# Query and key parts stored once per part, stack loads with 8 KB rows, and row scores 8 slots earlier

### What is the reference?

```python
h = layernorm(x) * (1 + ca) + sa                 # shift, scale, gate from c @ wmod
x = x + ga * scan_block(h)                       # rmsnorm, W_in, tanh/sigmoid, h=(1-dt)h+dt*u, W_out
h = layernorm(x) * (1 + cb) + sb
x = x + gb * ffn(h)                              # sigmoid(xr Wr) * (relu(xk Wk)^2 Wv)
# layer 1
q, k, v = heads(h @ Wq.T), heads(h @ Wk.T), heads(h @ Wv.T)
sim = einsum('bhid,bhjd->bhij', q, k) / sqrt(8)  # causal mask
e = exp(sim - max(sim)); attn = e / (sum(e) + exp(denom_bias))
x = x + ga * (attn @ v) @ Wo.T + bo ...          # then layernorm, ffn, gate as above
```

### What was edited?

The parts are stored once each, as (half, part, channel, head pair, token); before, the key's parts were stored in six slots, with repeats made by the store. Each stack load now moves rows of 8 KB, and the key's repeats are made by the loads (six for the key where there were two). The weights' channel order is changed to match. The key's split moves up by one or two slots (T_REST_K, T_PART2_K, T_PART3_Q, T_PART3_K), so that its second part comes ahead of the next batch's tanh at slot 84. Stores and loads start at slots 82 and 84, in one block each. T_ROW goes from 106 to 98, and with it T_MAX, T_COL, T_PV and T_TURN; T_OC and what follows stay.

```diff
-LOADS = 2 * (PARTS + 1)
+LOADS = 2 * 2 * PARTS
...
-T_REST_K = 83
-T_PART2_Q = 83
-T_PART2_K = 85
-T_PART3_Q = 84
-T_PART3_K = 86
+T_REST_K = 82
+T_PART2_Q = 82
+T_PART2_K = 83
+T_PART3_Q = 83
+T_PART3_K = 84
 T_V = 90
-T_STORE_Q = 85
-T_STACK_Q = 87
-T_STORE_K = 88
-T_STACK_K = 92
+T_STORE = 82
+T_STACK = 84
 T_GATE1 = 104
-T_ROW = 106
+T_ROW = 98
 T_MAX = T_ROW + SLOTS
 T_COL = T_ROW + 2 * SLOTS
 T_PV = T_COL + SLOTS
 T_TURN = T_PV + SLOTS + 2
 T_LOAD_GB = 165
-T_OC = T_TURN + 2 * SLOTS + 5
+T_OC = 173
 T_X3 = T_OC + 7
...
-        q_dram = nc.dram_tensor("q_parts", (2, PARTS, HD, H, L), BF16).ap()
-        k_dram = nc.dram_tensor("k_parts", (2, NS, HD, H, L), BF16).ap()
+        q_dram = nc.dram_tensor("q_parts", (2, 2, PARTS, HD, H // 2, L), BF16).ap()
+        k_dram = nc.dram_tensor("k_parts", (2, 2, PARTS, HD, H // 2, L), BF16).ap()
...
-        k_stack = sb("k_stack", [P, 2, H, L], BF16)
+        k_stack = sb("k_stack", [P, 2, 2, H // 2, L], BF16)
...
-                for n, (store, stack) in enumerate(((T_STORE_Q, T_STACK_Q), (T_STORE_K, T_STACK_K))):
-                    stores = 16 * (1 + PARTS) * b + 16 * (1, 1 + PARTS)[n]
-                    if T == store:
-
-                        for done in ("part1_done", "part2_done", "part3_done"):
-                            sp.wait_ge(s[done], 2 * b + n + 1)
+                if T == T_STORE:
+
+                    for part in range(PARTS):
+                        for n, parts in enumerate((q_dram, k_dram)):
+                            sp.wait_ge(s[f"part{part + 1}_done"], 2 * b + n + 1)
                             stand_alone(sp, b)
-                    if T == store and n == 0:
-                        load(q_dram[q].rearrange("j d h l -> (d h) j l"), qk_part[:, 0], "parts_stored")
-                    elif T == store:
-                        slot = 0
-                        for part in range(PARTS):
-                            m = PARTS - part
-                            load(k_dram[q, slot:slot + m].rearrange("j d h l -> (d h) j l"),
-                                 qk_part[:, 1, part].unsqueeze(1).broadcast_to([P, m, L]), "parts_stored")
-                            slot += m
-                    if T == stack:
-                        sp.wait_ge(s["parts_stored"], stores)
-                        stand_alone(sp, b)
-                    if T == stack and n == 0:
-                        sp.wait_ge(s["stacks_loaded"], 16 * LOADS * b)
-                        stand_alone(sp, b)
-                        sp.wait_ge(s["col_ready"], floor0(NU * NG * (b - 1)))
+                            load(parts[q, :, part].rearrange("s d t l -> s (d t) l"), qk_part[:, n, part],
+                                 ("q_stored", f"k{part + 1}_stored")[n])
+                if T == T_STACK:
+                    sp.wait_ge(s["stacks_loaded"], 16 * LOADS * b)
+                    stand_alone(sp, b)
+                    sp.wait_ge(s["col_ready"], floor0(NU * NG * (b - 1)))
+                    stand_alone(sp, b)
+                    sp.wait_ge(s["q_stored"], 16 * PARTS * (b + 1))
+                    stand_alone(sp, b)
+                    for half in range(2):
+                        row = HALF * half
+                        for m in range(PARTS, 0, -1):
+                            load(q_stack[row:row + HD * m, q],
+                                 q_dram[q, half, 0:m].rearrange("j d t l -> (j d) t l"), "stacks_loaded")
+                            row += HD * m
+                    row = 0
+                    for part in range(PARTS):
+                        m = PARTS - part
+                        sp.wait_ge(s[f"k{part + 1}_stored"], 16 * (b + 1))
                         stand_alone(sp, b)
                         for half in range(2):
-                            row = HALF * half
-                            for m in range(PARTS, 0, -1):
-                                load(q_stack[row:row + HD * m, q],
-                                     q_dram[q, 0:m].rearrange("j d (t s) l -> s (j d) t l", s=2)[half],
-                                     "stacks_loaded")
-                                row += HD * m
-                    elif T == stack:
-                        for half in range(2):
-                            load(by_half(k_stack[HALF * half:HALF * (half + 1), q], half),
-                                 k_dram[q].rearrange("j d (t s) l -> s (j d) t l", s=2)[half],
+                            first = HALF * half + row
+                            load(k_stack[first:first + HD * m, q, half],
+                                 k_dram[q, half, part].unsqueeze(0).broadcast_to([m, HD, H // 2, L]),
                                  "stacks_loaded")
+                        row += HD * m
...
-            a = a.reshape(H, HD, D).transpose(1, 0, 2).reshape(D, D)
+            a = a.reshape(H // 2, 2, HD, D).transpose(1, 2, 0, 3).reshape(D, D)
```

More of the change, by code:

```diff
@@ L246, in build @@
         hc1_ps hc1_done q_ps q_full k_ps k_full v_ps v_done
-        part1_done rest_done part2_done part3_done parts_stored stacks_loaded
+        part1_done rest_done part2_done part3_done q_stored k1_stored k2_stored k3_stored stacks_loaded
         gbo_done xbo_done wog1_done wg1_done
@@ L273, in tiles @@
             return t.rearrange("p (t c) -> p t c", t=NT)
-        def by_half(t, half):
-            return t.rearrange("p (t s) l -> p s t l", s=2)[:, half]
         def group_at(T, start):
@@ L356, in _ @@
                 for half in range(2):
-                    load(by_half(k_stack[KA + PARTS * half:KA + PARTS * (half + 1), q], half),
+                    load(k_stack[KA + PARTS * half:KA + PARTS * (half + 1), q, half],
                          neg_one[:, :].unsqueeze(1).broadcast_to([PARTS, H // 2, L]), "ones_loaded")
@@ L461, in _ @@
             nc.gpsimd.memset(neg_one[:, :], -1.0).then_inc(s["k_zero"], 1)
-            nc.gpsimd.memset(k_stack[:, 1].rearrange("p h l -> p (h l)").bitcast(F32), 0.0)\
+            nc.gpsimd.memset(k_stack[:, 1].rearrange("p s t l -> p (s t l)").bitcast(F32), 0.0)\
                 .then_inc(s["k_zero"], 1)
@@ L788, in row_unit @@
                         pe.matmul(dst[HP * half:HP * (half + 1), c0:c0 + size],
-                                  q_stack[0:KA, q, t, HP * i:HP * (i + 1)], k_stack[0:KA, q, 2 * t + half, 0:size],
+                                  q_stack[0:KA, q, t, HP * i:HP * (i + 1)], k_stack[0:KA, q, half, t, 0:size],
                                   start=(n == 0), stop=False, skip_group_check=True)
@@ L803, in col_unit @@
                         pe.matmul(dst[HP * half:HP * (half + 1), c0:c0 + size],
-                                  k_stack[0:KB, q, 2 * t + half, HP * i:HP * (i + 1)], q_stack[0:KB, q, t, HP * i:L],
+                                  k_stack[0:KB, q, half, t, HP * i:HP * (i + 1)], q_stack[0:KB, q, t, HP * i:L],
                                   start=(n == 0), stop=False, skip_group_check=True)
@@ L934, in _ @@
         def _(dve):
-            nc.vector.memset(k_stack[:, 0].rearrange("p h l -> p (h l)").bitcast(F32), 0.0)\
+            nc.vector.memset(k_stack[:, 0].rearrange("p s t l -> p (s t l)").bitcast(F32), 0.0)\
                 .then_inc(s["k_zero"], 1)
```

### Where does the old version spend its time?

The page is one execution under the profiler, slowest core; times in us unless marked ns, Lnnn a source line. Parts: engine busy times, 40 slices in busy tenths (PEclk is TensorE's granted clock), DMA queues, the critical chain, the costliest instruction groups (busy, mean ns, idle before and its releaser), DMA issues.

```text
span 602.6 us, 15519 instructions
## 1 busy us (share of the span) xinstructions
PE 498.4 (83%) x5692; PEld 302.2 (50%) x5692; DVE 378.1 (63%) x1050; ACT 292.0 (48%) x523; POOL 243.5 (40%) x377
## 2 busy tenths in 40 slices
PE   6878539678888898889688989798989896899795
PEld 3657326254535454455345554555456453555464
DVE  6554452677746786688657775787487764867322
ACT  0012501164655465655475557555665583556631
POOL 4254641463445174527344544454344330310211
PEclk9899859678977799899898999899999997999999
DMA  4200170053005300540036002700170036010010
GB/s 124 71 18 0 46 146 15 9 134 65 24 19 134 59 25 11 118 101 25 3 89 138 25 2 70 156 25 2 49 153 11 3 82 127 4 26 3 2 24 17
DMA packets 40776, 32.48 MB, mean 54 GB/s; under 512 B 7157, under 2 KB 39414, under 8 KB 40702
## 3 DMA queue, kind: packets, MB, share of 16 engines
q1 hardware_dynamic: 40702, 31.49, 22.7%
HBM read 19.43 MB, written 11.56 MB: 51 GB/s over the span
## 4 chain that ended last, share of the span: by engine, by line
PE 48%; DVE 27%; issue 12%; POOL 6%; ACT 4%; SPq 1%; DMA 1%; DVEq 1%; POOLq 0%; ACTq 0%
PE row_bank L788 9%; PE pv_bank L816 8%; DVE row_max L1049 7%; PE col_bank L803 5%; DVE x_hat L1020 4%; DVE stats L1009 4%; PE front L738 4%; PE end L738 3%; PE front L732 2%; POOL rstd L474 2%; PE pv_bank L746 2%; PE end L904 2%; PE front L894 2%; PE front L898 2%; DVE mean_var L1015 2%
## 5 line engine op out<-in xcount | busy, mean ns | idle before, releaser
L1049 DVE TENSOR_REDUCE row_max<-row_bank 128x1 f32<-128x384 f32 (+3 forms) x448 | 183.7, 454 | 130.3 <-PE row_bank L776 129.8
L655 ACT ACTIVATE probs<-col_bank 128x512 f32<-128x512 f32 x288 | 167.4, 594 | 112.6 <-PE col_bank L776 108.9
L788 PE MATMUL row_bank<-k_stack,q_stack 96*64 96x512 bf16 (+7 forms) x1024 | 121.3, 309 | 39.1 <-DVE row_max L1049 32.8
L803 PE MATMUL col_bank<-q_stack,k_stack 102*64 102x512 bf16 (+7 forms) x1024 | 116.3, 298 | 8.7 <-DMA q_stack<-max_rows 5.5
L788 PEld LDWEIGHTS row_bank<-k_stack,q_stack 96*64 96x64 bf16 x1024 | 41.9, 112 | 117.6 <-DVE row_max L1049 70.5
L816 PE MATMUL pv_bank<-probs,v_aug 128*32 128x512 f32 (+7 forms) x1024 | 81.5, 426 | 0.0
L776 PE MATMUL row_bank<-mask_row,identb 128*64 128x128 bf16 (+1 forms) x576 | 64.9, 222 | 0.0
L776 PE MATMUL col_bank<-mask_col,identb 128*64 128x128 bf16 (+1 forms) x576 | 64.5, 220 | 0.0
L803 PEld LDWEIGHTS col_bank<-q_stack,k_stack 102*64 102x64 bf16 x1024 | 47.4, 115 | 21.8 <-ACT probs L655 7.3
L746 PE MATMUL pv_bank<-mask_row,identb 128*128 128x256 bf16 x376 | 48.3, 291 | 3.9 <-POOL max_wide L460 3.0
L746 PEld LDWEIGHTS pv_bank<-mask_row,identb 128*128 128x128 bf16 x376 | 39.2, 105 | 12.4 <-POOL max_wide L460 3.0
(11 more groups left out here) (153 smaller groups left out, 746.2 us busy)
## 6 DMA issues: line engine op xcount, KB each, us to landing
k_stack<-k_parts SPq DMA_DIRECT2D x16, 384.0 KB
q_parts<-qk_part SPq DMA_DIRECT2D x8, 384.0 KB, 2.7
q_stack<-q_parts SPq DMA_DIRECT2D x16, 192.0 KB
k_parts<-qk_part SPq DMA_DIRECT2D x8, 384.0 KB, 3.7
mod<-mod_rows SPq DMA_DIRECT2D x8, 320.0 KB, 3.1
x_in<-in_L_attn_x SPq DMA_DIRECT2D x8, 256.0 KB, 2.9
q_stack<-q_parts SPq DMA_DIRECT2D x16, 128.0 KB
k_parts<-qk_part SPq DMA_DIRECT2D x8, 256.0 KB, 4.8
```

What stands on the lines that cost most here:

```text
L655: nc.scalar.activation(probs[:, g % 2, k], col_bank[(g + k) % 2][:, :], ACT.Exp)\
L788: pe.matmul(dst[HP * half:HP * (half + 1), c0:c0 + size], q_stack[0:KA, q, t, HP * i:HP * (i + 1)], k_stack[0:KA, q, 2 * t + half, 0:size] ...
L803: pe.matmul(dst[HP * half:HP * (half + 1), c0:c0 + size], k_stack[0:KB, q, 2 * t + half, HP * i:HP * (i + 1)], q_stack[0:KB, q, t, HP * i: ...
L1049: op = nc.vector.tensor_reduce(dst[:, pair, i:i + 1], src[:, c0:c0 + HP * (i + 1)], AX_X, ALU.max)
```

### How fast was the old version?

| | |
|---|---|
| time, median of 3 runs | 605.98 us (604.44 to 607.4) |
| the profiled execution: time, span | 604.39 us, 602.6 us |
| granted TensorE clock, mean | 0.922 |
| busy: PE, DVE, ACT, POOL | 83%, 63%, 48%, 40% |
| chain that ended last: PE, DVE, issue | 48%, 27%, 12% |
| PE col_bank (L803) waited for DMA q_stack<-max_rows | 5.5 us in all, 3 times |
| PE row_bank (L788) waited for DVE row_max (L1049) | 32.8 us in all, 33 times |
| DMA q_stack and k_stack loads, issues per batch | 8 |
| DMA packets, under 2 KB | 40776, 39414 |

### Faster or slower?

Slower: a run takes 23.5% more time than it did.

The kernel after takes 746.62 us (median; 743.26 to 749.76), the kernel before 605.21 us in the runs beside it: ratio 1.235, 95% interval 1.225 to 1.2449, or 141 us more. Every engine is busy for nearly as long as before; TensorE's share of the span falls from 83% to 69%.

The account below looks back on a forecast made before the run. Steady part bound by TensorE and short waits between TensorE, VectorE and ScalarE; only fill and drain can move. 606 + 2 (crowding) - 7.7 (drain) + 1 (output store) - 2 (max_rows) = about 599 us, range 592 to 605.

Parts of the forecast that it names:

- The stored parts and the stacks are not waited for: Steady part: TensorE and short waits between TensorE, VectorE and ScalarE bind; stored parts and stacks cause no waiting.
- The key loads are issued some 4 us earlier and land by the filler's end, 87 us: Fill: key loads, issued at 82.90 us before, go some 4 us earlier and land when the filler ends, near 87 us.
- The drain gives 7.7 us: Pipeline's end: batch 7's column and weighting work after batch 6's last product starts is done eight slots earlier, saving 7.7 us.
- The wait for batch 6's output store: Drain: batch 7's residual has to wait for the store of batch 6's output, giving back 1 us.
- The columns and the weighting, eight slots earlier, crowd the fill for 2 us: Fill: columns and weighting run eight slots ahead in a stretch where TensorE was busy 10.02 of 15 us; 2 us charged.
- The wait for max_rows shrinks by 2 us: Column units: their 5.5 us wait for max_rows may shrink as stack loads leave the queue sooner; 2 us taken off.
- The way to slower, 611 us: Load issues and slot order delay max_rows loads or row scores about 1 us per batch, crowded fill delays batch two; slower 0.09.

### Why was the prediction wrong, and what the change cost?

The forecast was 599 us, a gain of 7 us; the kernel takes 746.62 us beside 605.21 us before, a ratio of 1.235 (1.225 to 1.2449).

**The main cause: the new transfers run on a few of the 16 DMA engines.** A store of one part has a destination with the slowest dimension 2 (the half), a key load that repeats a part has 3 or 2 (the repeat), where the old ones had 128 and 48 rows. While the six stores of the first batch ran, from 65.5 to 81.4 us, the mean busy share of the DMA engines was 0.12, that is 2 of 16, and at the end of the key loads 0.11. The stores took 15.9 us, the last key load landed 14.15 us after its issue, and TensorE waited 19.1 us per batch on average, 152.6 us in all, for the key stack, where it had not waited before. With the slots of the change and the rows of 8 KB kept, and the transfers made wide again (each store cut in two with the key's repeats in it, the key stack in two loads of 48 rows), the time fell from 746.6 to 627.7 us: 119 of the 141 us. The number of transfers is not the cause: cutting each store in two alone took off 66 us with more stores, and cutting the key loads alone 38 us with more loads. In six of the eight batches the small loads of the row maxima, issued behind the stack loads on the same queue, landed within 1 us or so of the key stack (10.5 to 12.5 us after their issue), so the narrow transfers held up both inputs at once. The Trainium skill, page "DMA: Bandwidth & Descriptors", section "Why a DMA increments its semaphore by 16 and not by 1", gives the number of engines as the largest up to 16 that divides the slowest dimensions of both sides; the shares agree for 2 (0.12 to 0.14), for 8 (0.51 to 0.54) and for 16 (0.93 and more).

**The second cause: the slots, 21 us.** The kernel before with nothing but its slots changed took 626.3 us, and TensorE waited 33.7 us for the key stack. In its steady part the last of the key's three bfloat16 parts is ready at 190.8 us, its stores start at 198.2 us behind the query's store and six query loads, the two key loads at 204.1 us, and the row scores stand some 20 us, 14 slots of about 1.5 us, behind that last part, where they had 20 slots. Which of the slots does it, the row scores' or the queue's, was not tried on the transfers of before.

What each variant with the row scores at slot 98 had beside these waits is nearly constant (the profiled execution's time, the wait of TensorE's row scores for the key stack in it, the difference):

| variant | time | wait | time less wait |
|---|---|---|---|
| the change | 749.8 | 152.6 | 597.2 |
| each store cut in two, one per half | 679.5 | 84.0 | 595.5 |
| each key load cut into loads of 8 rows | 711.5 | 113.0 | 598.5 |
| both cuts | 659.9 | 65.1 | 594.8 |
| all transfers wide, 8 KB rows | 626.2 | 31.1 | 595.1 |
| slots alone | 625.8 | 33.7 | 592.1 |

The last column is arithmetic on six kernels and not a run, but it says that a microsecond of this wait cost about a microsecond, and that some 6 to 12 us of gain against the 604.4 us of before lie under it. Of what the gain is made is shown in part only: 6 us left the drain, and TensorE's waits for VectorE's row maxima in front of row scores fell from 32.8 to 9.9 us, against 20 us more of TensorE's own busy time.

Point by point:

- **"The stored parts and the stacks are not waited for"**: true of the kernel before, and taken as true of the kernel after, where TensorE waited 152.6 us for the stacks. This is the step that failed. The transfers were costed by their number, their rows and the start of their issue; how many engines a transfer of the new shape would use was not asked. The number of packets fell by 35%, the bytes by 10%, and the mean DMA share from 22.7% to 14.4%: three numbers that look like relief, and the last was the symptom.
- **"The key loads are issued some 4 us earlier and land by the filler's end, 87 us"**: the filler ended at 87.13 us as forecast. The key loads were issued from 83.64 us, not 79, because the stores took until 81.4 us, and landed at 101.2 us. With all transfers wide, the first row unit ran at 88.94 us, right behind the filler, so the picture of the fill was right for transfers of that width.
- **"The drain gives 7.7 us"**: before, the last weighting ended 578.67 - 570.95 = 7.7 us after the start of batch 6's last product; in the kernel after it ends 724.02 - 722.31 = 1.7 us after it. 6 us of the drain did go. The wait for batch 6's output store, for which 1 us was charged, does not show: the residual starts 5.3 us after the last weighting in both.
- **"The columns and the weighting, eight slots earlier, crowd the fill for 2 us"**: no run shows this term by itself.
- **"The wait for max_rows shrinks by 2 us"**: the wait for the loaded row maxima in front of the column scores fell from 5.5 to 1.8 us, but only as the row scores in front of it waited longer. With stores and key loads cut and the row scores back at slot 106 it came out as 67.3 us, and the time as 647.5 us: small loads behind the stack loads landed 6 to 11 us after their issue, where one in the chain of before took 2.4 us.
- **The way to slower, 611 us**, by the queue's issues and the order of slots, was a true mechanism; with the slots alone it came to 626 us. It was read from the fill, where the first batch has an empty queue, and not from a batch of the steady part; and the larger cause was not among the rivals.

### What carries over to other kernels?

Before a change of layout, write down for each transfer the slowest dimension of both sides as the program passes it, and how many engines that leaves: a half, a repeat or a part in front turned 16-engine transfers into 2- and 3-engine ones here, though bytes and packets fell. A DMA share that stays near 2/16 or 8/16 in a stretch where someone waits for a load is a reason to look at the shape of the transfer in flight, and not a sign of an idle DMA. And work is moved up only as far as its inputs arrive in the steady part, which is read from a middle batch and the queue in front of them.

### What did the runs show of the hardware that was not expected?

- Fewer engines are not slower in proportion. With two at work on the stores 48 GB/s were moved (71.0 to 81.4 us), 24 GB/s each; with eight 78 to 111 GB/s, 10 to 14 each; with sixteen, in full stretches, 164 to 208 GB/s, 10 to 13 each. Key loads with rows of 8 KB on all engines (164 to 172 GB/s) were no faster than key loads with rows of 1 KB (181 GB/s).
- A narrow store also holds up its issuer: the last stores on two engines took SyncE 2.63 us each to issue, against 0.5 to 0.6 us for the first ones. With each store cut in two, the last ones took 1.2 us per pair.
- A small load of 3 KB issued behind the stack loads of the same queue landed late, and how late went with them: 10.5 to 12.5 us after its issue in the changed kernel, 6 to 11 us with both cuts and slot 106, 4.4 to 6.7 us with wide loads of 8 KB rows, 2.8 to 3.1 us with wide loads of 1 KB rows (the loads in each kernel's chain).
- TensorE's granted clock was at the lower level (0.50, 1.2 GHz) at the end of the wait (95.0 to 101.2 us), after it had stood idle; the first row matmul pair behind the wait took 0.64 us, against 0.41 us behind the filler in the kernel with wide transfers.
- TensorE's busy time rose from 498.4 to 518.1 us with the same 5692 matmuls, but not through the long waits: it was 513.2 to 519.4 us in every variant with the row scores at slot 98, whose waits for the key stack ran from 31 to 153 us, and 498.5 us with them at slot 106, with 67 us of waiting for the maxima. Why the slots do it was not tried.
